# Gated Toeplitz stage: results in line buffers of their own with the channel steps innermost, H turned back with rows and columns swapped

## What was changed

Results of the Toeplitz products no longer go back into the buffers of the inputs: `yw` and `yh` are buffers of their own, laid out (line, s) instead of (s, line), in a fourth region of the arena and in the region that `xw` leaves. ScalarE's eviction therefore writes each run of 128 lines at a step of 32 elements, and the turns back read without a step. The H turn is one instruction for a group, not one for each image, and writes (image, column, half, row) without a step into `hx`; the gate on GpSimd and the sum on VectorE read `hx` with a step of 32 elements, one image at a time, and write `chh`. ScalarE's wait for `ch_ready` ahead of the spectral spread falls away, and the semaphore counts follow.

```diff
--- before.py
+++ after.py
@@ -128,7 +128,7 @@
         xnT = sb("xnT", [E, GROUPS, GTOK])
         gate = sb("gate", [E, CH, B * TOK])
         bd = sb("bd", [E, 2, 2, SB, CH * N])
-        gtu_arena = sb("gtu_arena", [P, 2 * CH * B * TOK + NF * B * NH])
+        gtu_arena = sb("gtu_arena", [P, 4 * CH * B * TOK])
         ex = sb("ex", [P, 2, KT, TOK])
         rpe_h = sb("rpe_h", [P, RPE])
         rpe_q = sb("rpe_q", [P, RPE])
@@ -157,14 +157,18 @@
 
 
         CV = CH * B * TOK
-        region = [gtu_arena[0:E, k * CV:(k + 1) * CV] for k in range(3)]
+        region = [gtu_arena[0:E, k * CV:(k + 1) * CV] for k in range(4)]
         v_ch = region[0].rearrange("p (b i c j) -> p b i c j", b=B, i=N, c=CH)
 
         xw = region[1].rearrange("p (s n) -> p s n", s=SB)
         xh = region[2].rearrange("p (s n) -> p s n", s=SB)
 
+        yw = region[3].rearrange("p (n s) -> p n s", s=SB)
+        yh = region[1].rearrange("p (n s) -> p n s", s=SB)
+
         cw = region[0].rearrange("p (c t) -> p c t", c=CH)
-        chh = region[1].rearrange("p (c t) -> p c t", c=CH)
+        hx = region[2].rearrange("p (b j c i) -> p b j c i", b=B, j=N, c=CH)
+        chh = region[3].rearrange("p (c b t) -> p c b t", c=CH, b=B)
 
         LX = NF * B * NH
         xf = [gtu_arena[:, o:o + LX].rearrange("p (f b n) -> p f b n", f=NF, b=B) for o in (2 * CV, 0)]
@@ -218,6 +222,21 @@
         def toks(r):
             return slice(GTOK * r, GTOK * (r + 1))
 
+        def images(r):
+            return range(GB * r, GB * (r + 1))
+
+        def grid(t, b):
+
+            return t[:, :, TOK * b:TOK * (b + 1)].rearrange("p c (i j) -> p c i j", i=N)
+
+        def conv_h(b):
+
+            return hx[:, b, :, :, :].rearrange("p j c i -> p c i j")
+
+        def out_h(b):
+
+            return chh[:, :, b, :].rearrange("p c (i j) -> p c i j", i=N)
+
 
 
 
@@ -387,8 +406,9 @@
 
             def gate_h(l, r):
 
-                pool.wait_ge(ch_ready, GB * (GROUPS * l + r + 1))
-                nc.gpsimd.tensor_tensor(chh[:, :, toks(r)], chh[:, :, toks(r)], gate[:, :, toks(r)], ALU.mult).then_inc(gh_pool, 1)
+                pool.wait_ge(ch_ready, GROUPS * l + r + 1)
+                for b in images(r):
+                    nc.gpsimd.tensor_tensor(out_h(b), conv_h(b), grid(gate, b), ALU.mult).then_inc(gh_pool, 1)
 
             pool.wait_ge(consts_set, 4)
             for i in range(RL + 1):
@@ -511,9 +531,10 @@
             def lines(l, first=0, last=2 * 8):
 
                 for k in range(first, last):
-                    dst = xh if k // 8 else xw
+                    dst = yh if k // 8 else yw
                     act.wait_ge(toep_done, 16 * l + k + 1)
-                    nc.scalar.activation(dst[:, 4 * (k % 8):4 * (k % 8) + 4, :], ps[0:E, toep_bank(l, k // 8, k % 8), :].rearrange("p (s n) -> p s n", s=4),
+                    nc.scalar.activation(dst[:, :, 4 * (k % 8):4 * (k % 8) + 4].rearrange("p n s -> p s n"),
+                                         ps[0:E, toep_bank(l, k // 8, k % 8), :].rearrange("p (s n) -> p s n", s=4),
                                          ACT.Copy).then_inc(conv_ready, 1)
 
             def standardise(r):
@@ -526,8 +547,6 @@
             def spread(h, r):
 
                 act.wait_ge(fft_done, 2 * r + h + 1)
-                if h == 0:
-                    act.wait_ge(ch_ready, B)
                 for n in range(NH):
                     nc.scalar.activation(xf[h][:, :, GB * r:GB * (r + 1), n].rearrange("p f b -> p b f"),
                                          ps[:, fft_bank(r, h), 0:GB * NF].rearrange("p (b f) -> p b f", b=GB), ACT.Identity,
@@ -742,7 +761,7 @@
 
 
                 if axis and r in H_POOL:
-                    pe.wait_ge(gh_pool, len(H_POOL) * l + H_POOL.index(r) + 1)
+                    pe.wait_ge(gh_pool, GB * (len(H_POOL) * l + H_POOL.index(r) + 1))
                 elif axis:
                     pe.wait_ge(gh_dve, l + 1)
                     pe.wait_ge(conv_ready, 16 * (l + 1))
@@ -752,7 +771,7 @@
                     else:
                         pe.wait_ge(gw_dve, len(W_DVE) * l + W_DVE.index(r) + 1)
                     pe.wait_ge(conv_ready, 16 * l + 8 + 4 + r + 1)
-                src = chh if axis else cw
+                src = chh.rearrange("p c b t -> p c (b t)") if axis else cw
                 for t in range(GT):
                     for c in range(CH):
                         mm = nc.tensor.matmul(ps[:, r, t * E:(t + 1) * E], src[:, c, (GT * r + t) * P:(GT * r + t + 1) * P],
@@ -1094,7 +1113,7 @@
                 dve.wait_ge(xh_ready, B * (l + 1))
                 n0 = GB * N * r
                 nc.vector.transpose(cw.rearrange("p c (n j) -> p n c j", j=N)[:, n0:n0 + GB * N, :, :],
-                                    xw[:, :, n0:n0 + GB * N].rearrange("p s n -> p n s")).then_inc(cw_ready, 1)
+                                    yw[:, n0:n0 + GB * N, :]).then_inc(cw_ready, 1)
 
             def gate_w(l, r):
                 dve.wait_ge(cw_ready, GROUPS * l + r + 1)
@@ -1105,22 +1124,24 @@
 
                 dve.wait_ge(conv_ready, 16 * (l + 1))
                 dve.wait_ge(cw_ready, GROUPS * (l + 1))
-                for b in range(GB * r, GB * (r + 1)):
-                    nc.vector.transpose(chh.rearrange("p c (b i j) -> p b j c i", b=B, j=N)[:, b, :, :, :],
-                                        xh[:, :, b * N:(b + 1) * N].rearrange("p s n -> p n s")).then_inc(ch_ready, 1)
+                n0 = GB * N * r
+                nc.vector.transpose(hx[:, GB * r:GB * (r + 1), :, :, :].rearrange("p b j c i -> p (b j) (c i)"),
+                                    yh[:, n0:n0 + GB * N, :]).then_inc(ch_ready, 1)
 
             def sum_products(l):
 
                 r = H_SUM
-                dve.wait_ge(ch_ready, B * (l + 1))
-                nc.vector.tensor_tensor(chh[:, :, toks(r)], chh[:, :, toks(r)], cw[:, :, toks(r)], ALU.add).then_inc(sum_ready, 1)
+                dve.wait_ge(ch_ready, GROUPS * (l + 1))
+                for b in images(r):
+                    nc.vector.tensor_tensor(out_h(b), conv_h(b), grid(cw, b), ALU.add).then_inc(sum_ready, 1)
 
             def gate_sum(l):
 
                 r = H_SUM
-                dve.wait_ge(sum_ready, l + 1)
+                dve.wait_ge(sum_ready, GB * (l + 1))
                 dve.wait_ge(u_ready, u_group(l, r))
-                nc.vector.tensor_tensor(chh[:, :, toks(r)], chh[:, :, toks(r)], gate[:, :, toks(r)], ALU.mult).then_inc(gh_dve, 1)
+                dst = chh.rearrange("p c b t -> p c (b t)")[:, :, toks(r)]
+                nc.vector.tensor_tensor(dst, dst, gate[:, :, toks(r)], ALU.mult).then_inc(gh_dve, 1)
 
             def toeplitz_back(l):
```

## What the kernel has to compute

```python
xn = srms(x)
u = silu(xn @ Wu + bu)
v = silu(xn @ Wv + bv)                      # 192 channels: 6 heads of 32
a_h = tno_coeffs(H, ...)                    # Toeplitz coefficients per channel
a_w = tno_coeffs(W, ...)
out = tno_apply(v, a_h, -3) + tno_apply(v, a_w, -2)   # Toeplitz along H plus Toeplitz along W
out = u * out
return out @ Wo + bo + x
```

## Where the time went without the edit

| | before |
|---|---|
| time, median of 3 runs | 209.01 us (207.67 to 213.77) |
| profiled execution, own time / span | 206.73 us / 204.9 us |
| busy: PE, DVE, ACT, POOL | 178.6, 150.3, 120.6, 76.1 us |
| share of the chain that ended last: PE, DVE, ACT, POOL | 38%, 37%, 10%, 4% |
| gate activations on ScalarE (L502), 32 of them, mean of one | 682 ns |
| line evictions on ScalarE (L516), 32 of them, mean of one | 600 ns |
| turns into lines on VectorE (L1075, 96x1024; L1081, 96x512), mean of one | 1932 ns; 1178 ns |
| gate of W on GpSimd (L386), mean of one | 2361 ns |

### Its profile

How to read it: one execution, slowest core, us unless ns; L and a number is a source line. 1 busy time by engine, 2 the same in 40 slices (tenths; PEclk the granted TensorE clock), 3 DMA queues, 4 the chain that set the end, 5 groups by cost and what they waited for, 6 DMA issues and landing times.

```text
span 204.9 us, 5174 instructions
## 1 busy us (share of the span) xinstructions
PE 178.6 (87%) x2173; PEld 148.7 (73%) x2173; DVE 150.3 (73%) x307; ACT 120.6 (59%) x221; POOL 76.1 (37%) x86
## 2 busy tenths in 40 slices
PE   7688899999994978998979999978399988679994
PEld 6345368799994878997944779633399977578993
DVE  2678999599999998246587525999934999853344
ACT  2499969782706999248347446499478710165531
POOL 1578485073918930000135413540000739221100
PEclk9999999999999799999999999999979999975999
DMA  5999910000000000000000000000000000000022
GB/s 143 283 317 400 331 33 3 5 3 3 3 3 0 5 0 0 3 0 0 3 2 0 0 3 0 0 2 0 3 0 3 3 3 0 2 0 0 3 76 77
DMA packets 5451, 8.80 MB, mean 43 GB/s; under 512 B 2412, under 2 KB 4652, under 8 KB 5300
## 3 DMA queue, kind: packets, MB, share of 16 engines
q1 hardware_dynamic: 5428, 8.47, 13.2%
HBM read 7.68 MB, written 0.79 MB: 41 GB/s over the span
## 4 chain that ended last, share of the span: by engine, by line
PE 38%; DVE 37%; ACT 10%; issue 6%; POOL 4%; DMA 3%; SPq 1%; DVEq 0%; ACTq 0%
DVE gtu_arena L1109 7%; PE ps L785 6%; DVE gtu_arena L1096 6%; PE ps L816 4%; PE ps L737 4%; PE ps L826 4%; ACT gtu_arena L532 4%; PE ps L702 4%; DVE gtu_arena L1075 4%; POOL rstd L364 3%; PE ps L796 3%; DMA xs<-in_lw 3%; PE ps L805 3%; PE ps L773 3%; DVE gtu_arena L1116 2%
## 5 line engine op out<-in xcount | busy, mean ns | idle before, releaser
L364 POOL TENSOR_TENSOR rstd<-var,half_neg 128x4 f32<-128x4 f32 x20 | 20.4, 1018 | 57.6 <-DVE var L1012 30.9
L737 PEld LDWEIGHTS ps<-gtu_arena,bd 32*32 32x32 f32 x768 | 29.4, 109 | 6.1 <-issue 6.1
L737 PE MATMUL ps<-gtu_arena,bd 32*32 32x128 f32 x768 | 30.4, 277 | 3.6 <-DVE gtu_arena L1075 3.2
L758 PE MATMUL ps<-wo_sb,gtu_arena 96*128 96x96 f32 x224 | 27.4, 281 | 2.0 <-POOL gtu_arena L391 1.0
L758 PEld LDWEIGHTS ps<-wo_sb,gtu_arena 96*128 96x128 f32 x224 | 26.2, 195 | 2.9 <-issue 1.3
L702 PE MATMUL ps<-xnT,wuv_sb 96*128 96x512 f32 x48 | 23.1, 604 | 0.6 <-ACT gate L502 0.5
L502 ACT ACTIVATE gate<-ps,const_sb 32x512 f32<-32x512 f32 (+1 forms) x32 | 21.8, 682 | 2.7 <-PE ps L702 2.0
L516 ACT ACTIVATE gtu_arena<-ps 96x512 f32<-96x512 f32 x32 | 18.1, 600 | 8.2 <-PE ps L737 7.9
L386 POOL TENSOR_TENSOR gtu_arena<-gtu_arena,gate 96x1024 f32<-96x1024 f32 x4 | 9.4, 2361 | 31.9 <-DVE gtu_arena L1096 25.0
L1096 DVE STREAM_TRANSPOSE gtu_arena<-gtu_arena 96x1024 f32<-96x1024 f32 x8 | 15.0, 1930 | 7.9 <-ACT gtu_arena L516 7.9
L479 ACT ACTIVATE sq<-xt 128x384 f32<-128x384 f32 x12 | 6.2, 518 | 23.4 <-DVE xt L1139 17.9
(11 more groups left out here) (101 smaller groups left out, 327.1 us busy)
## 6 DMA issues: line engine op xcount, KB each, us to landing
spec_arena<-in_w SPq DMA_DIRECT2D x1, 3456.0 KB, 17.4
xt<-in_x SPq DMA_DIRECT2D x4, 192.0 KB, 5.5
out<-xs SPq DMA_DIRECT2D x3, 192.0 KB, 1.9
rows_sb<-in_rows SPq DMA_DIRECT2D x1, 528.0 KB, 8.6
xs<-in_lw SPq DMA_DIRECT2D x1, 512.0 KB, 5.8
ow_sb<-in_ow SPq DMA_DIRECT2D x1, 384.0 KB, 7.0
mrows_sb<-in_mrows SPq DMA_DIRECT2D x1, 320.0 KB, 3.0
wuv_sb<-in_wuv SPq DMA_DIRECT2D x1, 288.0 KB, 6.5
```

The lines of the kernel that those rows point to most:

```text
L364: nc.gpsimd.tensor_tensor(rstd[:, ph, tiles(r)], var[:, ph, tiles(r)], half_neg[:, :], ALU.pow).then_inc(rstd_ready, 1)
L737: mm = nc.tensor.matmul(ps[quadrant(g), toep_bank(l, axis, k), P * (s % 4):P * (s % 4 + 1)], bd[quadrant(g), l, axis, s, :], src[quadrant( ...
L758: mm = nc.tensor.matmul(ps[:, r, t * E:(t + 1) * E], src[:, c, (GT * r + t) * P:(GT * r + t + 1) * P], wo_sb[:, l, c, :], start=((axis == ...
```

## Timing with the edit

The edit cost 5.4% of the run time.

The kernel takes 218.19 us (median of 4 runs, 217.37 to 218.69) against 208.35 us before: ratio 1.0541, 95% interval 1.0486 to 1.0595. It is slower by some 10 us, and lies above the forecast range.

The account below looks back on a forecast made before the run. The prediction took VectorE to set the pace in both gated Toeplitz stages; +2.5 us in the first and -0.8 in the second made +1.7 together, for 210.7 us, range 206.0 to 214.0.

Parts of the forecast that it names:

- The turns: VectorE's W and H turns in the Toeplitz stages: 1.15 us each without strides, 4.6 for W and 4.6 for H, instead of 7.5 and 8.
- The evictions: ScalarE's 32 evictions from PSUM, now written at a step of 32 elements: 1.02 us each instead of 0.59.
- 1.5 us later and 1.3 us earlier: End of the H turns: first stage 57.6 instead of 56.17, second stage 172.1 instead of 173.41.
- The step that failed: Behind the H turns: stepped sum and gate stand longer beside GpSimd, whose gates also begin later; adds about 1 us.
- +2.5 us in the first stage: First Toeplitz stage: H turns end 1.5 us late, and slower sum and gate add about 1 us.
- -0.8 in the second: Second Toeplitz stage: turns end at 172.1 instead of 173.41, and the slower sum gives some of that back.
- GpSimd's gates of H: GpSimd's gates in the Toeplitz stages: begin later, with 7.09 us for three taken from the profile before.
- The rival named in the forecast: Stepped evictions hide behind TensorE's pace; turns save 3.6 and over 5 us; about 201 us; faster by over 2%: 0.14.

## Afterwards

### Why the prediction was wrong

The forecast was 210.7 us, 206.0 to 214.0; measured were 218.2. The main cause is the step itself, which the change takes from VectorE's turns and puts on ScalarE's evictions and GpSimd's gates, two links of one chain: with both of these steps taken away the kernel took 203.85 us, against 208.59 for the kernel before beside it (its results then lie in the wrong order, so this is a price and no repair). The evictions are the larger link: with them alone put back to runs without a step, the kernel took 209.95 us, ratio 1.0064 to before instead of 1.0541 (by the traces 5.3 us of that gain lie in the two Toeplitz stages, 3.4 ahead of them, where the code is the same). The steps act in two ways that overlap: by the longer chain, and by TensorE's clock, which falls behind TensorE's waits for it.

- **The turns were right.** The forecast took 1.15 us for a turn without a step; they take 1.21 us against 1.93. The Trainium skill, page "SBUF — State Buffer", section "Door 1: The DMA port swizzle", says that SBUF delivers full bandwidth within lines of 16 bytes and that each access to a new line pays. The traces agree in direction: turns fall from 1.93 to 1.21 us as the step goes, evictions rise from 0.60 to 1.11 us as it comes.
- **The evictions were nearly right.** The forecast took 1.02 us each; eight in a row take 7.33 us, 0.92 each. Counted from the first Toeplitz product, the last H turn ends at 25.4 us (25.7 before) in the first stage and 25.1 (26.6 before) in the second. The forecast was 1.5 us later and 1.3 us earlier. So the stepped evictions used up what the shorter turns save, and no more; the loss against the kernel before lies behind the turns.
- **The step that failed: about 1 us for all that lies behind the H turns.** The forecast took VectorE to set the pace to the end of the stage and put about 1 us on its sum and gate; with the turns that made +2.5 us in the first stage and -0.8 in the second. In the traces the first stage grew by 5.97 us and the way from the second to the end by 2.17. In the first stage sum and gate together went from 3.4 to 6.6 us; the forecast had both read with a step, but the gate does not. VectorE was done with them 2.95 us later than before, close to the +2.5, but by luck, as the turns came earlier than forecast and the sum and gate took longer. And VectorE no longer sets the pace: its share of the chain that ended last fell from 37% to 19%, while ScalarE's rose from 10% to 21% and GpSimd's from 4% to 12%.
- **In the same step GpSimd's gates of H were put at no change.** They were carried over at 7.1 us a stage; they take 11.3. They begin 22.1 us behind the first Toeplitz product and not 19.7, since the evictions are late, and end at 33.5 and not 26.8. Part of that is the stepped read: 1.53 us for half a gate (the work of one image) against 1.25 without, both beside the turns. The other part is what stands beside it: the short turns bring VectorE's sum and gate forward onto GpSimd's gates, and a stepped half then costs up to 2.33 us, a mean of two, while the sum of 2.2 us becomes 4.2. As an estimate from these means, six halves at 1.25 us are 7.5 us, the step adds 1.7, and VectorE's work beside them the remaining 2.1. The forecast saw that the sum and the gate would suffer from GpSimd, and left out that GpSimd would suffer from them. The Trainium skill, page "SBUF — State Buffer", section "Who interferes with whom", says that a VectorE instruction with two SBUF inputs contends with a GpSimd instruction that reads SBUF, and that one with at most one, outside its two-port modes, does not. The trace agrees: even without its step half a gate takes 1.25 us beside the turns and 2.03 beside the two-input sum and its gate.
- **What the forecast left out altogether: TensorE's clock.** Behind a wait of 1.4 us for a gate the granted clock falls to 0.50, and from 62 to about 75 us everything on TensorE runs at 1.2 GHz. With TensorE's waits filled with throwaway transposes and nothing else changed, the kernel after took 210.14 us instead of 218.33; the kernel before, treated alike, 206.47 instead of 208.19. By the traces about 4 of the 8 us lost in the two stages are the clock, the other 4 the longer chain; this split is an estimate. The Trainium skill, page "TensorE: Matmul & The Clock Gate", section "What's actually happening", says that the throttled state is the default and that activity releases it; the run with filled waits agrees, at a clock of 1.00 in the first stage where the kernel after had 0.87.
- **The rival named in the forecast did not come.** It had the stepped evictions hide behind TensorE, for 201 us. They did not hide: in the first stage VectorE waited 5.0 us for them ahead of the W turns and 3.0 ahead of the H turns, where the kernel before waited 2.1 and nothing. But its size was fair: with the steps of evictions and gates both taken away the kernel took 203.85 us. What the turns save is real, and is paid back on ScalarE, GpSimd and TensorE.
- **Taking the gates' step away alone hardly helped**, 216.79 us: the gates got 1.5 us shorter in the first stage and 2.5 in the second, and TensorE's clock was lost for longer in the second (64 records of projections in 13.97 us against 7.38 with the evictions' step away instead). With the waits filled as well the same kernel took 210.59 us (205.49 to 216.14); with the clock thus held, the two stages were 0.9 and 1.1 us shorter than with stepped gates.

What stays open: the exact shares. The part of the program ahead of the stages varies by some 4 us between traces, and the clock falls in a different place from run to run. Half and half is an estimate from one trace of each kernel; medians of all executions give the clock 6.5 of 10.1 us, those of the executions within 1.5% of the fastest 4.9 of 9.4, ratios to the kernel before some 1 of 8. What the stepped sum on VectorE costs by itself was not tried.

### What to carry to other kernels

A step does not vanish when the layout is turned; it moves to whoever writes or reads the other side, so price it on each engine, and follow the chain to the last one that reads. When a stage on one engine gets shorter, ask which two-input operations will now run beside which GpSimd work, and price both of them, and ask which engine then ends last. Where TensorE waits between small products, count the products behind the wait at half its clock, and try a filling of the wait before judging a change of layout by its time.

### What the hardware showed beyond expectation

Records of stepped evictions are 1.11 us long and yet follow each other every 0.92 us (eight in 7.33), while those without a step take 0.59 us, or 0.52 in a row (five in 2.60): a record's length overstates what the stepped form costs in a row. Behind a gap of 1.4 us in TensorE's work the clock stood at 0.50, and it stayed there for over 10 us though TensorE was busy most of that time. Two flat gates of 512 elements on GpSimd cost 2.5 us while VectorE turns, hardly more than one of 1024 (2.36), so splitting it was nearly free. VectorE's gate and GpSimd's last two gates look like turns taken: VectorE's ends 1.12 us behind the end of GpSimd's fifth (63.97 to 65.09), GpSimd's sixth 1.38 us behind VectorE's (66.47), each a little less than it takes beside no such work (1.22 and 1.53). This is read from one trace.
